# Attention scores on 64-row halves of the array, the softmax bias on VectorE, and one more unit between cast and value product

## The chip, the cores and the metric

The kernel runs on one core of a Trainium2 chip. The metric is the device time of one execution in microseconds (us); for the kernel before it is the median of three runs. One execution was also recorded by the hardware profiler; its timeline counts from the first instruction (0) to the last (1417.7 us).

## The reference

The input is x, 16 x 128 tokens of 256 features, and a context of the same shape. In two steps:

```
q, k, v = heads of layernorm(x) @ Wq + bq, ctx @ Wkv + bkv        (16 heads of 16)
q, k: quantised per head row to -127..127 (symmetric);  v: per column over all keys
attn = softmax(q k^T) over ALL 2048 keys;  attn: quantised per row to 0..255, scale = max/255
x = x + tanh(g_xattn) * ((attn @ v) @ Wp + bp)
h = layernorm(x);  scores = sqrt(softplus(h @ router^T));  top 4 of 32 experts by scores + bias
x = x + tanh(g_ffn) * (sum over the 4 of share * expert(h) + shared_expert(h))
expert(h) = (silu(clip(h Wg)) * clip(h Wu)) Wd,  width 128
```

The batch is flattened for the attention: 2048 queries against 2048 keys in each of 16 heads.

## The kernel before, in words

**Stages.** Setup (to 154 us) normalises x, projects and quantises q, k and v, and turns q and k so that features lie on partitions. Attention follows (to about 1108 us), with the router's work woven in. The routed experts fill the rest.

**Layout.** One head has 16 features, held four times over (the slots of `q4`: three hold parts of a k value, or copies of a q value), so a head takes 64 partitions and a pair of heads 128. kT holds pairs: the even head on partitions 0 to 63, the odd one on 64 to 127. qT before holds one 128x128 tile for each head, with zeros in the other head's 64 partitions, so each score matmul runs over all 128 rows and half of them add nothing. The zeros come from a GpSimd memset of the whole qT (L179), and the halves are copied in by ScalarE (L300, L301, L303) and VectorE (L415). The rounded v lies for a while in the last two tiles of qT, which are cleared again by L186.

**Units.** A unit u is one block of 128 queries (t = u / 16) and one head (h = u % 16): 256 units, 16 to a block. Every engine runs its own loop over i, and works in step i on units at fixed lags:

- TensorE: four score matmuls of 512 keys for unit i into banks 0 and 1 in turn (`pe_scores_max`), for the row maximum; the same four again for unit i-3 into two pairs of banks, for the exponential; sixteen value matmuls (PV, L578) of unit i-7, in two runs of eight. All score matmuls are issued at L541.
- VectorE: four reductions (L817) of unit i, each freeing its bank; after each odd i one reduction over the two units' partial maxima (`umax`, L848).
- GpSimd: the cast (L715) of the turned bytes of unit i-6 to bf16, and after each odd i the bias of two units in two dependent instructions, -scale*max (L742) and + ln 255 (L744).
- ScalarE: two exponentials (L613) of 1024 keys for unit i-3, written as bytes, with row sums.
- SyncE: for each unit a DMA that turns the bytes (L864); now and then it also loads an expert's weights, 384 KB, into the part of qT that is no longer needed.

Each engine's instructions run in the order of the code; semaphores tie the engines. A bank of PSUM is written again once its reader is done (`s_max`, `s_exp`), pT has NB = 3 buffers, a PV waits for its cast (`s_wide`), the cast for the PV three units back (`s_pv`).

**Around a block's end.** After unit 15 of a block its sums are added on GpSimd (L730), inverted on VectorE (L832), bounded on GpSimd (L732) and multiplied onto the output on VectorE (L836). Then 34 slots (four to a step) hold the output projection, the layernorm and the router's logits of the block (`*_post`), mainly small VectorE instructions (Newton steps, L625 to L634). After every fourth block the router's activation runs for four blocks at once on GpSimd (`helper_post`, over 27 slots), and then 16 indirect DMAs from GpSimd (L706), one every 8 slots.

Of the kernel before, what the change touches and what calls it, by code (L numbers as in the profile page):

```python
# [6 lines left out]
ALU = mybir.AluOpType  # L7
# [26 lines left out]
def build(nc, io):  # L34
# [14 lines left out]
    with ExitStack() as ctx:  # L49
# [49 lines left out]
        Q_END, K_END = NT * H * P, NT * H * P + PAIRS * T  # L99
        arena_b = arena[:].bitcast(BF16)  # L100
        qT = arena_b[:, 0:Q_END].rearrange("p (t h q) -> p t h q", t=NT, h=H)
# [27 lines left out]
        vTi = qT[:, NT - 2:NT].rearrange("p t h q -> p t (h q)")  # L129
# [14 lines left out]
        v_mm, v_s, v_round, v_mm4, v_s4, v_gone = (sem(n) for n in ("v_mm", "v_s", "v_round", "v_mm4", "v_s4", "v_gone"))  # L144
        proj, scaled, whole = sem("proj"), sem("scaled"), sem("whole")
        k_full, k_hi, k_rest, k_mid, slots4 = (sem(n) for n in ("k_full", "k_hi", "k_rest", "k_mid", "slots4"))
        turn4, kT_s, q_even, q_odd, q_odd_v = (sem(n) for n in ("turn4", "kT_s", "q_even", "q_odd", "q_odd_v"))
# [4 lines left out]
        def sp_setup():  # L152
            sync.dma_start(x_sb[:], io["x"].rearrange("(n p) d -> p n d", p=P)).then_inc(ld_x, 16)
            for src, dst in ((io["wq"], wq), (io["wkv"], wkv)):
# [5 lines left out]
                           arena[:, 0:E * REGION // P]).then_inc(slots_clear, 16)  # L160

        def pool_setup():
# [16 lines left out]
            gpsimd.memset(arena_b[:, 0:Q_END], 0.0).then_inc(zeroed, 1)  # L179
            for n in range(ITEMS):  # L180
# [36 lines left out]
        def pe_turn_item(n):  # L217
            b = n % 2
            for m in range(2):
# [3 lines left out]
                if 1 <= n <= KEYS:  # L223
                    tensor.wait_ge(kT_s, j - 1)
                elif n > KEYS and m == 0:
                    tensor.wait_ge(q_even, n - KEYS)
                elif n > KEYS:
                    tensor.wait_ge(q_odd, n - KEYS)
                    tensor.wait_ge(q_odd_v, n - KEYS)
# [57 lines left out]
        def act_turn_item(n):  # L287
            for m in range(2):
                j = 2 * n + m
                t = j if n < KEYS else j - NT  # L290
                tb = bank(4 + m).bitcast(BF16).rearrange("p (c t) -> p c t", c=PAIRS)
                scalar.wait_ge(turn4, j + 1)
                if n < KEYS:
                    scalar.copy(kT[:, :, t * P:(t + 1) * P], tb).then_inc(kT_s, 1)
                    continue
                if n == KEYS and m == 0:
                    scalar.wait_ge(slots_clear, 16)
                    scalar.wait_ge(v_gone, 1)
# [47 lines left out]
        def dve_setup():  # L346
# [18 lines left out]
            for n in range(ITEMS):  # L365
# [22 lines left out]
                if n == 1:  # L388
# [8 lines left out]
                    vector.wait_ge(zeroed, 1)  # L397
# [5 lines left out]
                if n > KEYS:  # L403
                    dve_turn_item(n - 1)
            dve_turn_item(ITEMS - 1)
            vector.tensor_scalar(neg_sq[:], sq[:], -1.0, None, ALU.mult).then_inc(sq_ready, 1)

        def dve_turn_item(n):
            t = 2 * n + 1 - NT
            tb = bank(5).bitcast(BF16).rearrange("p (c t) -> p c t", c=PAIRS)  # L410
            vector.wait_ge(turn4, 2 * n + 2)
            if n == KEYS:
                vector.wait_ge(slots_clear, 16)
                vector.wait_ge(v_gone, 1)
            vector.tensor_copy(qT[64:P, t, 1:H:2, :], tb[64:P]).then_inc(q_odd_v, 1)  # L415
# [8 lines left out]
        NW, NP, NB, MR = 3, 4, 3, 8  # L424
# [8 lines left out]
        nb_t = sb("nb_t", [P, MR])  # L433
# [18 lines left out]
        LAG_X, LAG_C, LAG_V = 3, 6, 7  # L452
# [3 lines left out]
        s_mm, s_max, s_two, s_neg, s_bias, s_sc, s_exp, s_pv = (  # L456
            sem(n) for n in ("s_mm", "s_max", "s_two", "s_neg", "s_bias", "s_sc", "s_exp", "s_pv"))
# [81 lines left out]
        def pe_score(out, u, k0):  # L539
# [743 lines left out]
```

## Time and profile before

| what | value |
|---|---|
| median of three runs | 1422.25 us (1421.16 to 1423.25) |
| the profiled execution | 1418.98 us |
| its span, first to last instruction | 1417.7 us |
| setup, to the first umax | 153.9 us |
| attention, first to last umax (128 of them) | 926.7 us |
| last exponentials, casts and PVs | 27.4 us |
| router's end and experts | 310 us |
| mean granted clock of TensorE | 0.87 |

A row of a table by windows gives a stretch, its length, the busy time and the number of instructions of PE, PEld, DVE, ACT and POOL in it, the granted clock, the busy share of the DMA engines and their GB/s. Of the clock, 1.00 is the upper level (2.4 GHz), 0.50 the lower (1.2 GHz), and a value between is a mix of both. A row of a timeline gives start and duration in us, engine, line, operation, output<-input, shape and count; a bracket is the idle time of that engine before it and what ended it. Rows that overlap are merged and counted (x8). PE is TensorE (PEld its weight loads), DVE VectorE, ACT ScalarE, POOL GpSimd. The ends of TensorE's instructions are modelled by the profiler, so distances are taken from starts.

### The profile page before, as it was taken

To read this page: it belongs to the slowest core of one execution; us is meant where nothing else is said; L and a number is where in the kernel's file an instruction comes from. 1 tells how busy PE (TensorE), PEld (TensorE's weight loads), DVE (VectorE), ACT (ScalarE), POOL (GpSimd) and SP (SyncE) were. 2 spreads that over 40 slices of the span, in tenths; PEclk is the share of its full clock that TensorE was granted. 3 is DMA by queue.
4 is the path that set the end of the run, shared out by engine and by line. 5 is a ranking of instruction groups with operands and counts; after the bars stand their busy time and mean duration, and the time that the engine had idled before them with its cause. 6 is when DMAs were issued, how large, how long until landed. Compare 5 with 4: busy or idle time off the path is not lost. (4 is left out here: it accounts for less than half of the span.)

```text
span 1417.7 us, 24071 instructions
## 1 busy us (share of the span) xinstructions
PE 1047.8 (74%) x7908; PEld 587.6 (41%) x7908; DVE 1067.7 (75%) x2375; ACT 810.8 (57%) x1444; POOL 899.2 (63%) x1001
## 2 busy tenths in 40 slices
PE   4978798888876877877678787677775459999810
PEld 2555244444433333433333343333332237888600
DVE  5657899899877887987778798687874459666653
ACT  1446697787765757776476776657675014555200
POOL 8253375575676767667685765867777645555376
PEclk9989799989977989898798998989997569999955
DMA  4000264455433554444343454334544414555344
GB/s 157 0 1 1 45 105 85 91 93 97 92 70 64 79 92 76 90 89 69 75 86 72 81 93 95 68 67 76 89 85 77 149 36 124 164 161 162 104 131 128
DMA packets 306926, 124.83 MB, mean 88 GB/s; under 512 B 278019, under 2 KB 296835, under 8 KB 306548
## 3 DMA queue, kind: packets, MB, share of 16 engines
q1 hardware_dynamic: 296274, 99.94, 34.4%
q0 software_dynamic: 9712, 20.95, 5.8%
q10 hardware_dynamic: 818, 2.39, 0.4%
q8 instruction: 66, 1.08, 0.3%
q14 instruction: 56, 0.46, 0.1%
HBM read 39.16 MB, written 16.96 MB: 40 GB/s over the span
## 5 line engine op out<-in xcount | busy, mean ns | idle before, releaser
L613 ACT ACTIVATE room<-banks,nbias,sq 128x1024 uint8<-128x1024 f32 x512 | 615.3, 1203 | 272.1 <-PE banks L541 266.0
L541 PE MATMUL banks<-arena 128*128 128x512 bf16 x2048 | 615.3, 420 | 156.2 <-DVE hmax L817 149.2
L817 DVE TENSOR_REDUCE hmax<-banks 128x1 f32<-128x512 f32 x1024 | 661.0, 684 | 79.7 <-PE banks L541 71.4
L715 POOL CAST room<-room 128x2048 bf16<-128x2048 uint8 x256 | 478.7, 1893 | 5.7
L541 PEld LDWEIGHTS banks<-arena 128*128 128x128 bf16 x2048 | 172.4, 102 | 421.7 <-DVE hmax L817 317.2
L578 PEld LDWEIGHTS banks<-arena,room 128*128 128x128 bf16 x4096 | 180.5, 100 | 176.5 <-POOL room L715 85.9
L578 PE MATMUL banks<-arena,room 128*128 128x16 bf16 x4096 | 182.3, 171 | 67.1 <-POOL room L715 67.1
L742 POOL TENSOR_TENSOR nb_t<-umax,neg_sq 128x2 f32<-128x2 f32 x128 | 25.0, 195 | 252.8 <-DVE umax L848 190.1
L1193 POOL DMA_INDIRECT room<-x_norm,spare x95 | 93.7, 987 | 69.6 <-PE banks L959 61.7
L1034 ACT ACTIVATE room<-room 128x128 f32<-128x128 f32 x111 | 34.3, 309 | 131.1 <-DVE room L1061 131.1
L979 PE MATMUL banks<-arena,room 128*128 x380 | 100.8, 389 | 0.0
L613 ACT ACTIVATION_READ_ACCUMULATOR room<-banks,nbias,sq 128x1 f32 x512 | 98.6, 193 | 0.0
L1061 DVE TENSOR_SCALAR room<-banks 128x256 f32<-128x256 f32 x111 | 46.9, 423 | 51.9 <-PE banks L979 49.9
L1217 POOL DMA_INDIRECT room<-y_rows,y_i x64 | 61.0, 953 | 37.5 <-DMA y_rows<-room 18.3
L706 POOL DMA_INDIRECT slots<-token,pos_i x64 | 66.7, 1043 | 26.9 <-issue 16.9
L993 PE MATMUL banks<-arena 128*128 (+1 forms) x222 | 72.0, 408 | 13.0 <-DVE arena L1074 13.0
L979 PEld LDWEIGHTS banks<-arena,room 128*128 128x128 f32 x380 | 66.4, 195 | 5.7
L1162 DVE SCALAR_TENSOR_TENSOR x_sb<-room,share,x_sb 128x256 f32<-128x256 f32 x64 | 30.8, 483 | 43.0 <-DMA room<-y_rows,y_i 42.8
L993 PEld LDWEIGHTS banks<-arena 128*128 128x128 f32 x222 | 41.1, 198 | 27.0 <-DVE arena L1074 14.2
L832 DVE RECIPROCAL norm<-norm 128x16 f32<-128x16 f32 x16 | 4.0, 253 | 56.1 <-POOL norm L730 56.1
L1029 ACT COPY room<-banks 128x256 f32<-128x256 f32 x95 | 35.5, 374 | 18.8 <-PE banks L959 18.8
L959 PE MATMUL banks<-ident,room 128*128 128x128 f32 x190 | 37.7, 281 | 5.0 <-DMA room<-x_norm,spare 5.0
(242 smaller groups left out, 1072.4 us busy)
## 6 DMA issues: line engine op xcount, KB each, us to landing
arena<-in_experts SPq DMA_DIRECT2D x33, 384.0 KB, 3.9
y_rows<-room SPq DMA_DIRECT2D x95, 128.0 KB
room<-room SPq DMA_TRANSPOSE x256, 3.0
x2T<-in_ctxT ACTq DMA_DIRECT2D x1, 2048.0 KB, 9.8
x_sb<-in_x SPq DMA_DIRECT2D x1, 2048.0 KB, 14.7
x_norm<-xn SPq DMA_DIRECT2D x16, 128.0 KB, 1.7
out_y<-x_sb SPq DMA_DIRECT2D x16, 128.0 KB, 2.5
room<-x_norm,spare POOLq DMA_INDIRECT x95, 3.2
```

The costliest lines, as they stand in the source:

```text
L541: return tensor.matmul(out, qT[:, t, h, :], kT[:, h // 2, k0:k0 + 512], start=True, stop=True)
L578: ins = tensor.matmul(bank(7)[:, cols], pT[:, v % NB, kt // 2, :, kt % 2], v_int[:, kt, cols], start=(kt == 0), stop=(kt == NT - 1))
L613: scalar.activation(words[:, a % NW, half * (T // 2):(half + 1) * (T // 2)], banks[:, b0:b0 + 2, :].rearrange("p m n -> p (m n)"), ACT.Exp ...
L706: gpsimd.indirect_dma_start(out=io["slots"], out_offset=bass.IndirectOffsetOnAxis(ap=pos_i[:, t, k:k + 1].bitcast(U32), axis=0), in_=token ...
L715: gpsimd.tensor_copy(pT[:, u % NB], bytes_T[:, u % NP]).then_inc(s_wide, 1)
L817: vector.tensor_reduce(hmax[:, u % MR, m:m + 1], bank(j % 2), AX.X, ALU.max).then_inc(s_max, 1)
L959: ins = tensor.transpose(bank(j % 2)[:, c * P:(c + 1) * P], xg[:, g % NX, c * P:(c + 1) * P], ident[:])
L979: ins = tensor.matmul(bank(b)[:, 0:2 * I], src[:, c, :], w, start=(c == 0), stop=(c == C - 1))
L993: tensor.matmul(bank(6 + j % 2)[:, 0:D], hidT[:, j % R, :], w, start=True, stop=True).then_inc(t_down, 1)
L1061: vector.tensor_scalar(gu[:, q, :], bank(b)[:, 0:2 * I], 7.0, -7.0, ALU.min, ALU.max).then_inc(t_clip, 1)
L1193: gpsimd.indirect_dma_start(out=xg[:, g % NX, :], out_offset=None, in_=io["x_norm"], in_offset=bass.IndirectOffsetOnAxis(ap=rows_i[:, g:g ...
L1217: gpsimd.indirect_dma_start(out=yg[:, m % NG, :], out_offset=None, in_=io["y_rows"], in_offset=bass.IndirectOffsetOnAxis(ap=y_i[:, m:m + 1 ...
```

## The change

Scores: qT holds pairs as kT does, without zeros; a score matmul takes 64 partitions of each, the lower half for an even head and the upper for an odd one. Units i and i-3 differ in parity, and the order of issue becomes max, exp, max, exp. The memsets and partial copies of setup go; the zeros for the list of slots get a tile of their own.

Bias: L742 and L744 become one VectorE instruction a unit, issued two units at a time after the second reduction of each even step. The block's sum and bound move from GpSimd to VectorE as well.

Lags: PV works on unit i-8, and pT has four buffers (NB = 4). The cast stays at i-6, and in GpSimd's step it now stands behind two slots of posts and not one. The two runs of eight PVs stay two runs of eight; each now stands behind the second and the fourth pair of scores. Weights fit into the freed half of qT earlier, so more loads come in the second and third block.

```diff
-        qT = arena_b[:, 0:Q_END].rearrange("p (t h q) -> p t h q", t=NT, h=H)
+        qT = arena_b[:, Q_START:Q_END].rearrange("p (t c q) -> p t c q", t=NT, c=PAIRS)
...
-            gpsimd.memset(arena_b[:, 0:Q_END], 0.0).then_inc(zeroed, 1)
+            gpsimd.memset(zeros[:], 0.0).then_inc(zeroed, 1)
...
-                if n == 1 + NT // 4:
-                    gpsimd.wait_ge(v_s4, NT // 4)
-                    gpsimd.memset(vTi, 0.0).then_inc(v_gone, 1)
...
-                if m == 0:
-                    scalar.copy(qT[0:64, t, 0:H:2, :], tb[0:64])
-                    scalar.copy(qT[64:P, t, 1:H:2, :], tb[64:P]).then_inc(q_even, 1)
                 else:
-                    scalar.copy(qT[0:64, t, 0:H:2, :], tb[0:64]).then_inc(q_odd, 1)
+                    scalar.copy(qT[:, t], tb).then_inc(turned_s, 1)
...
-            vector.tensor_copy(qT[64:P, t, 1:H:2, :], tb[64:P]).then_inc(q_odd_v, 1)
...
-        NW, NP, NB, MR = 3, 4, 3, 8
+        NW, NP, NB, MR = 3, 4, 4, 8
-        LAG_X, LAG_C, LAG_V = 3, 6, 7
+        LAG_X, LAG_C, LAG_V = 3, 6, 8
...
-        def pe_score(out, u, k0):
+        def pe_score(out, u, m):
             t, h = divmod(u, H)
-            return tensor.matmul(out, qT[:, t, h, :], kT[:, h // 2, k0:k0 + 512], start=True, stop=True)
+            rows_h = slice(h % 2 * 64, h % 2 * 64 + 64)
+            return tensor.matmul(out, qT[rows_h, t, h // 2, :], kT[rows_h, h // 2, m * 512:(m + 1) * 512],
+                                 start=True, stop=True)
...
+            for kt in range(m // 2 * NT // 2, (m // 2 + 1) * NT // 2):
+                ins = tensor.matmul(bank(7)[:, cols], pT[:, v % NB, kt // 2, :, kt % 2], v_int[:, kt, cols],
+                                    start=(kt == 0), stop=(kt == NT - 1))
...
         def pe_attention():
             for i in range(U + LAG_V):
+                for m in range(4):
                     if i < U:
+                        pe_scores_max(i, m)
+                    if 0 <= i - LAG_X < U:
+                        pe_scores_exp(i - LAG_X, m)
+                    pe_post(4 * i + m)
+                    if i >= LAG_V:
+                        pe_values(i - LAG_V, m)
...
                 pool_post(4 * i)
+                pool_post(4 * i + 1)
                 if 0 <= i - LAG_C < U:
                     pool_widen(i - LAG_C)
-                    gpsimd.tensor_tensor(n, psums[:, t, :, 0], psums[:, t, :, 1], ALU.add).then_inc(n_sum, 1)
-                    gpsimd.tensor_scalar(n, n, 1e-8, None, ALU.max).then_inc(n_max, 1)
-                    gpsimd.tensor_tensor(nb_t[:, two], umax[:, two], neg_sq[:, t, h:h + 2], ALU.mult).then_inc(s_neg, 1)
-                    gpsimd.tensor_scalar(nbias[:, two], nb_t[:, two], LN255, None, ALU.add).then_inc(s_bias, 1)
...
+        def dve_bias(u):
+            t, h = divmod(u, H)
+            if u % 2 == 0:
+                if u >= MR:
+                    vector.wait_ge(s_exp, 2 * (u + 1 - MR) + 2)
+                vector.wait_ge(s_two, u // 2 + 1)
+            vector.tensor_scalar(nbias[:, u % MR:u % MR + 1], umax[:, u % MR:u % MR + 1], neg_sq[:, t, h:h + 1], LN255,
+                                 ALU.mult, ALU.add).then_inc(s_bias, 1)
```

## Rows read from the trace of the kernel before

**Rows 1.** The attention stage as one window, to its last umax.

```profile
153.90:1080.60 926.70, 723.33 (x6248) 351.46 (x6248) 772.20 (x1535) 651.41 (x1048) 629.42 (x712) 0.90 0.45 83
```

**Rows 2.** Blocks by windows, cut at every eighth umax: four of sixteen.

```profile
153.88:196.05 42.17, 38.54 (x304) 17.13 (x304) 40.31 (x72) 37.79 (x60) 25.66 (x28) 0.95 0.49 85
196.05:248.50 52.45, 44.36 (x399) 22.27 (x399) 47.47 (x94) 40.88 (x67) 33.51 (x34) 0.93 0.47 92
...
410.05:482.31 72.26, 50.26 (x405) 23.37 (x405) 51.83 (x112) 41.17 (x65) 53.80 (x77) 0.81 0.36 65
482.31:542.04 59.73, 45.43 (x400) 22.26 (x400) 49.16 (x94) 41.28 (x67) 42.05 (x42) 0.91 0.50 89
```

**Rows 3.** Lines by shape, 154 to 1081 us: count, busy, mean ns, idle before.

```profile
L817 DVE TENSOR_REDUCE hmax<-banks 128x1 f32<-128x512 f32 x1016 | 655.9, 684 | 77.4 <-PE banks L541 69.4 <-DVE small L628 0.3
...
L715 POOL CAST room<-room 128x2048 bf16<-128x2048 uint8 x250 | 467.4, 1893 | 5.4
...
L627 DVE TENSOR_TENSOR small<-small 128x1 f32<-128x1 f32 x45 | 36.5, 811 | 0.0
L744 POOL TENSOR_SCALAR nbias<-nb_t 128x2 f32<-128x2 f32 x127 | 27.6, 217 | 11.3 <-POOL nb_t L742 0.2
L742 POOL TENSOR_TENSOR nb_t<-umax,neg_sq 128x2 f32<-128x2 f32 x128 | 25.0, 195 | 252.8 <-DVE umax L848 190.1 <-ACT room L613 62.3
...
L771 DVE TENSOR_SCALAR xn<-x_sb,mean_var,small 128x256 f32<-128x256 f32 x15 | 15.2, 1013 | 0.0
L632 DVE TENSOR_TENSOR small<-small 128x1 f32<-128x1 f32 x15 | 14.8, 987 | 0.5
...
L630 DVE TENSOR_SCALAR small<-small 128x1 f32<-128x1 f32 x45 | 6.5, 144 | 0.0
...
L832 DVE RECIPROCAL norm<-norm 128x16 f32<-128x16 f32 x15 | 3.8, 253 | 47.7 <-POOL norm L730 47.7
```

**Rows 4.** Timeline of a steady stretch at the upper clock: PE and DVE.

```profile
301.90 1.04 PE L541 MATMUL banks<-arena 128*128 128x512 bf16 x4
...
302.57 0.16 DVE L848 TENSOR_REDUCE umax<-hmax 128x2 f32<-128x8 f32 x1
302.65 4.92 DVE L817 TENSOR_REDUCE hmax<-banks 128x1 f32<-128x512 f32 x8
...
302.77 0.35 PE L578 MATMUL banks<-arena,room 128*128 128x16 bf16 x8
...
307.67 0.16 DVE L848 TENSOR_REDUCE umax<-hmax 128x2 f32<-128x8 f32 x1
```

**Rows 5.** Timeline of PE at the lower clock, working without a pause.

```profile
1070.64 1.87 PE L541 MATMUL banks<-arena 128*128 128x512 bf16 x4
1072.30 0.41 PE L578 MATMUL banks<-arena,room 128*128 128x16 bf16 x8
1072.56 0.74 PE L541 MATMUL banks<-arena 128*128 128x512 bf16 x2
```

**Rows 6.** Timeline in a block with indirect DMAs: POOL, and PE behind it.

```profile
489.79 1.05 POOL L706 DMA_INDIRECT slots<-token,pos_i  x1 [0.28 <-issue]
...
490.86 3.73 POOL L715 CAST room<-room 128x2048 bf16<-128x2048 uint8 x2
...
492.82 0.36 PE L578 MATMUL banks<-arena,room 128*128 128x16 bf16 x8 [1.06 <-POOL room L715]
```

**Rows 7.** Timeline of setup: weight loads for 128 rows, one row, 128 rows.

```profile
121.41 0.73 PEld L212 LDWEIGHTS banks<-wq,xT 128*128 128x128 f32 x4
122.48 0.29 PEld L214 LDWEIGHTS banks<-rows,ones 1*128 1x128 f32 x2 [0.33 <-issue]
123.10 0.73 PEld L212 LDWEIGHTS banks<-wq,xT 128*128 128x128 f32 x4 [0.33 <-issue]
```

**Rows 8.** Lines of setup: a VectorE and a GpSimd instruction.

```profile
L355 DVE TENSOR_SCALAR root_t<-mv 128x16 f32<-128x16 f32 x1 | 8.9, 8873 | 0.0
...
L186 POOL MEMSET arena<- 128x4096 bf16 x1 | 3.5, 3520 | 0.9 <-ACT arena L330 0.9
```

More of the change, by code:

```diff
@@ L222, in pe_turn_item @@
                     tensor.wait_ge(slots4, n + 1)
[L223 to L229, printed above, removed]
+                if n > 0:
+                    tensor.wait_ge(turned_s, j - 1)
                 tb = bank(4 + m).bitcast(BF16)
@@ L293, in act_turn_item @@
                 if n < KEYS:
[L294 to L298, printed above, removed]
-                if m == 0:
-                    scalar.copy(qT[0:64, t, 0:H:2, :], tb[0:64])
-                    scalar.copy(qT[64:P, t, 1:H:2, :], tb[64:P]).then_inc(q_even, 1)
+                    scalar.copy(kT[:, :, t * P:(t + 1) * P], tb).then_inc(turned_s, 1)
                 else:
-                    scalar.copy(qT[0:64, t, 0:H:2, :], tb[0:64]).then_inc(q_odd, 1)
+                    scalar.copy(qT[:, t], tb).then_inc(turned_s, 1)
         def act_setup():
@@ L718, in pool_attention @@
             gpsimd.wait_ge(sq_ready, 1)
+            gpsimd.wait_ge(slots_clear, 16)
             gpsimd.memset(choose[:], SENT)
@@ L842, in dve_attention @@
-                if i < U and i % 2 == 1:
-                    u = i - 1
-                    two = slice(u % MR, u % MR + 2)
-                    if u >= MR:
-                        vector.wait_ge(s_bias, (u - MR) // 2 + 1)
-                    vector.wait_ge(s_max, 4 * u + 8)
-                    vector.tensor_reduce(umax[:, two], hmax[:, two, :], AX.X, ALU.max).then_inc(s_two, 1)
-                dve_post(4 * i + 3)
+                        dve_max(i, m)
+                    if m == 1 and i % 2 == 0 and 2 <= i <= U:
+                        dve_bias(i - 2)
+                        dve_bias(i - 1)
@@ new lines, in dve_attention @@
+                    if last and m == 0:
+                        vector.wait_ge(s_exp, 2 * v + 2)
+                        vector.tensor_tensor(norm[:, t, :], psums[:, t, :, 0], psums[:, t, :, 1], ALU.add).then_inc(n_sum, 1)
+                    elif last and m == 1:
+                        vector.wait_ge(n_sum, t + 1)
+                        vector.reciprocal(norm[:, t, :], norm[:, t, :]).then_inc(n_rec, 1)
+                    elif last and m == 2:
+                        vector.wait_ge(n_rec, t + 1)
+                        vector.tensor_scalar(norm[:, t, :], norm[:, t, :], 1e-8, None, ALU.max).then_inc(n_max, 1)
+                    elif last:
+                        vector.wait_ge(n_max, t + 1)
+                        vector.wait_ge(s_pv, v + 1)
+                        vector.tensor_tensor(
+                            heads_out[:, t, :].rearrange("p (h d) -> p h d", h=H),
+                            bank(7)[:, 0:D].rearrange("p (h d) -> p h d", h=H),
+                            norm[:, t, :].unsqueeze(2).broadcast_to([P, H, HD]), ALU.mult).then_inc(n_out, 1)
@@ L851, in sp_load_weights @@
+                    if m == 3 and i < U and i % 2 == 1:
+                        u = i - 1
+                        two = slice(u % MR, u % MR + 2)
+                        if u >= MR:
+                            vector.wait_ge(s_bias, u - MR + 2)
+                        vector.wait_ge(s_max, 4 * u + 8)
+                        vector.tensor_reduce(umax[:, two], hmax[:, two, :], AX.X, ALU.max).then_inc(s_two, 1)
+                    dve_post(4 * i + m)
         def sp_load_weights(n):
@@ L866, in sp_attention @@
                     if (over > 0 and a % 4 in (1, 3) and a % H > LAG_X and loaded <= E
-                            and (loaded + 1) * FE * 4 <= over * H * P * 2):
+                            and (loaded + 1) * FE * 4 <= (Q_START + over * PAIRS * P) * 2):
                         sync.wait_ge(s_mm, 4 * over * H)
```

124 lines of the change are left out of this document (35 added, 89 removed).

## The prediction, made before the change was run

> **What bounds the kernel now.** I read the table of stages first: attention takes 926.7 us of the span, 3.62 us a unit, and no engine is full in it: VectorE is busy for 83%, TensorE 78%, ScalarE 70%, GpSimd 68% [rows 1]. Cut into blocks of 16 units, the stage shows four kinds [rows 2]. The first block, without any work of a finished one, takes 42.2 us. Six plain blocks take 52 to 55 us. Six blocks in which GpSimd issues indirect DMAs take 52 to 61 us (the last of these counts seven pairs). Three blocks in which GpSimd also computes the router's activation take 72 us, in which VectorE is busy for 52 us and GpSimd for 54 us.
>
> The timeline then says what sets the pace. In a quiet stretch at the upper clock two units take 5.10 us, from one umax to the next, and eight reductions fill 4.92 us of it without a gap, 0.615 each: VectorE paces it [rows 4]. TensorE starts four scores in 0.87 us (0.22 each). Where the clock is at its lower level and TensorE works without a pause, half a unit takes 1.92 us, four scores 1.66 and eight PVs 0.26, so two units take 7.7 us: TensorE paces it [rows 5]. The mean granted clock of 0.90 puts about 185 us of attention at the lower level [rows 1]. Where indirect DMAs are issued, GpSimd's chain closes a loop: umax, L742, L744, DMA, two casts of 3.73 us, and PE waits 1.06 us for the first of them [rows 6]; two units take 6.2 us there. After each block VectorE waits 3.2 us on average for the sum on GpSimd, which stands behind a cast (L832: 47.7 us in 15) [rows 3].
>
> One more cost lies inside VectorE's own time. L627 is an operation on one element a partition, with two inputs in SBUF; it takes 0.15 us, but its mean is 0.81. L632, as small, has a mean of 0.99, and L771, with 256 elements, 1.01. The surplus of the first two is 45 x 0.66 + 15 x 0.83 = 42 us. In the timeline the long ones start while a cast runs, and end with it. L630, as small and with one input in SBUF, stays at 0.144, casts or not [rows 3].
>
> **The change, term by term.**
>
> *Bias on VectorE: +22 us.* 256 instructions more. umax is followed by a reduction 0.08 us later [rows 4], an instruction that waits for nothing costs about 0.09 of VectorE's time, so 256 x 0.09 = 23, less some hidden in waits. A pair goes from 5.10 to 5.3. Lower bound 0.05 each (+13), upper bound the whole 0.144 of L630 [rows 3] plus a wait (+45). On GpSimd 25.0 + 27.6 us of work go, and the wait for umax (252.8 us of idle time before L742) with them [rows 3]. Who waited behind L742 were the casts.
>
> *GpSimd's chain, six blocks: -27 us.* They stand 5 us above plain ones on average. Without L742 and L744 GpSimd needs 3.73 + 1.05 + about 0.3 = 5.1 us for two units [rows 6], less than VectorE's 5.3, and it no longer starts behind umax. PV one unit later gives a late cast 2.6 us of cover, more than the 1.06 us that PE waits. I take 4.5 of the 5 in each. Lower bound of the gain: a third of it, if the DMAs and not the loop are to blame.
>
> *Three blocks with the activation: -30 us.* 72.3 against 52.5 for a plain one [rows 2]. The activation's instructions on GpSimd stay, some 20 us more of busy time than in a plain block [rows 2], in 27 slots, seven of its 16 steps, which last 18 us and need 13 for casts: GpSimd stays the bound there; what goes is two or three pairs of bias instructions, the wait for umax, and one unit's lag of cover. 10 us each, of 20; bounds 4 and 16.
>
> *The block's sum on VectorE: -17 us.* 47.7 us of waiting go, of which the blocks above already hold some; I count 38. New on VectorE are L730 and L732, 15 times 0.4 us, and L730 has two inputs in SBUF, as L627 has: with casts running 70% of the time, a start inside one waits 0.95 on average, 15 x 0.7 x 0.95 = 10; the bound's instruction may wait as well, 5. 38 - 6 - 10 - 5 = 17. Bounds 5 and 30.
>
> *Scores in halves: -13 us and, by a slower clock, +18 us.* At the upper clock the scores are hidden behind VectorE already. Two scores at once take 0.22 where two took 0.44, so half a unit costs TensorE 2 x 0.22 + 0.2 and two changes between 64 and 128 rows. The nearest rows of such a change are in setup: four weight loads for 128 rows are followed 1.07 us later by loads for one row, where four of these steps take 0.87, and two of those by 0.62 where two take 0.44; each change costs 0.18 to 0.20, and the load waits 0.33 for "issue" [rows 7]. They are f32 loads; for bf16 I take 0.15, with 0.10 and 0.20 as bounds. Then 0.94 us a half unit, against 1.33 on VectorE: hidden. At the lower clock it is 2 x 0.42 + 0.26 + 0.3 to 0.4 = 1.4 to 1.5, or 5.6 to 6.1 for two units where it was 7.7. About 60 of the 185 us are paced so, and lose a fifth: -13. But the clock follows how busy TensorE is: 0.95 in the block where it is busy for 91% of the time, 0.81 where for 70% [rows 2]. With half the score time its share falls to some 60%, so I expect about 0.75 in attention. Then half of the quiet pairs, about 32, take 5.9 in place of 5.3: +18.
>
> Here the Trainium skill speaks against the change: TensorEngine Tiling (Array Packing), Key Properties, says that changing the tiling mode drains TensorE; this order changes it four times a unit. It gives no price. TensorE: Matmul & The Clock Gate, Measured speedup vs the span model, has 3.07x for four row tiles; an estimate from it, 77% of the ideal, makes a pair of halves 0.28 us, which VectorE's pace hides as well at the upper clock.
>
> *Setup: -6 us.* L355, 16 elements, takes 8.87 us, until the 27 us memset on GpSimd is over [rows 8]; after it the transposes wait for xn, some 2 us of TensorE's. L186, 3.5 us plus 0.9 of wait, lies in GpSimd's chain of the key items [rows 8], and I count 3. The last copy of q saves 1. Bounds 2 and 9. *The end: +1*, one unit's lag more, with casts that are done earlier. Extra weight loads in the second and third block come from SyncE's queue between two turns; a cast has two units of room, and I cost them at nothing (up to 2 us each for ten, +20, if that room is gone).
>
> Sum: +22 - 27 - 30 - 17 - 13 + 18 - 6 + 1 = -52 us. From the profiled execution's 1419.0 that is 1367. That execution lies 3 us below the median, so I give 1370.
>
> **Rivals.**
>
> *A. TensorE stays at the lower clock (15%).* For it: its busy share at the upper clock falls towards one half, less than in any block now [rows 2]. Against: at 1.4 us in a half unit of 1.5 it would be nearly full, and full is what brings the clock back. Then 64 quiet pairs take up to 6.1 (+38 - 18) and the f32 products after each block double (15 x 1.5): +43, 1413 us.
>
> *B. The port makes it slower (8%).* The bias instruction waits for casts as L627 does. 128 pairs x 0.7 x 0.95 = +85: 1455 us. It decides from 52 us on, 60% of those pairs. For it: two of its operands come from SBUF, umax and neg_sq. Against: L630 never waits [rows 3]; but its scalars are constants in the instruction.
>
> *C. GpSimd's excess stays (15%).* The activation and the DMAs bound their blocks by GpSimd's own time, and lags change nothing: 45 of the 57 us are not won, 1415 us.
>
> *D. The halves don't run at once (7%).* Then TensorE's share and clock stay, and lower-clock pairs take 7.7 plus four changes; the terms -13 + 18 become +10: 1375 us.
>
> *E. More is won (15%).* The clock stays at 0.9 and GpSimd's work is fully covered: 18 + 20 + 10 less, 1322 us.
>
> **Numbers.** The likeliest, with 40%, is 1370. 1310 to 1415 takes in A, C, D and E to their centres and leaves out B. A measurement of this kernel can tell 0.2%, 3 us, from no change: faster 0.89, same 0.02, slower 0.09.
>
> **What the profile after would show.** Quiet pairs of 5.3 us between umax, eight reductions and two bias instructions of 0.09 each (B: mean over 0.5). Starts of a max score and an exp score within some ns (D: 0.22). Granted clock near 0.75 in attention (A: under 0.6). The six blocks near the plain ones' length, and the three near 62 (C: 57 and 70). L832 waits for nothing. Starts of the PVs 0.1 to 0.2 later than the scores' end. What would make me wrong is above all TensorE at the lower clock with changes of more than 0.2: then it is the pace everywhere.

## The result: 3.4% slower, and the profile after

| kernel | median us | runs | profiled span | granted clock |
|---|---|---|---|---|
| before | 1422.75 | 1421.16 to 1423.86 | 1417.7 | 0.870 |
| changed | 1469.39 | 1465.71 to 1476.39 | 1469.6 | 0.604 |

The ratio is 1.0335, 95% interval 1.0293 to 1.0376: slower by 47 us, where 52 less were forecast, and 54 us above the upper end of the range. Attention answers to [rows 1]: 982.7 us where it was 926.7. Blocks cut at every eighth umax answer to [rows 2]. The columns are those of [rows 1]; under the windows stands the line of the profile's page with the granted clock, in tenths, in forty slices of the span.

```profile
148.53:1131.25 982.72, 808.84 (x6212) 300.08 (x6212) 838.51 (x1816) 663.91 (x1045) 572.00 (x427) 0.50 0.44 78
```

```profile
148.53:194.68 46.15, 43.44 (x288) 12.80 (x287) 43.09 (x88) 39.39 (x60) 24.50 (x13) 0.50 0.44 80
194.68:254.15 59.47, 51.48 (x400) 19.25 (x400) 51.52 (x112) 41.92 (x67) 30.29 (x16) 0.50 0.58 100
...
432.50:506.37 73.87, 51.89 (x405) 19.66 (x405) 58.08 (x131) 41.91 (x67) 53.62 (x63) 0.50 0.36 64
506.37:567.53 61.16, 51.47 (x400) 19.26 (x400) 52.91 (x112) 41.92 (x67) 37.91 (x24) 0.50 0.45 72
```

```profile
PEclk9988555555555555555555555555555569999955
```

TensorE falls to its lower level (0.50, 1.2 GHz) as attention begins and stays there to its end, though it is busy for 51.5 of the 59.5 us of the second block: 87%, where before [rows 2] 85% went with 0.93. Over the whole of attention it is busy for 82%, where I had forecast some 60%. A plain block now costs as much as one with indirect DMAs.

The lines, by shape, answer to [rows 3]:

```profile
L773 DVE TENSOR_REDUCE hmax<-banks 128x1 f32<-128x512 f32 x1017 | 668.0, 684 | 103.1 <-PE banks L515 81.3 <-DVE small L720 0.4
...
L781 DVE TENSOR_SCALAR nbias<-umax,neg_sq 128x1 f32<-128x1 f32 x254 | 41.2, 204 | 0.0
L483 PE MATMUL banks<-wp,hT_t 128*128 128x256 f32 x60 | 36.6, 713 | 1.4
...
L803 DVE TENSOR_SCALAR norm<-norm 128x16 f32<-128x16 f32 x15 | 12.6, 842 | 0.0
L797 DVE TENSOR_TENSOR norm<-psums 128x16 f32<-128x16 f32 x15 | 7.2, 482 | 0.0
L746 DVE TENSOR_SCALAR w<-w 128x128 int32<-128x128 int32 x3 | 5.6, 1880 | 15.9 <-POOL w L635 15.9
```

The bias (L781) never waits for a cast: its mean is 0.20 and its longest 0.21 us. Its price in a pair is 0.19 to 0.21 (below). The f32 output projection (L483) takes 713 ns, 403 before. In a quiet stretch TensorE takes 1.44 us for half a unit, and VectorE waits for it; four scores take 1.12 us from their start to that of the PVs, where four full-height ones took 1.66 at this level [rows 5]. That they overlap is shown by e3 below.

```profile
311.30 0.38 PE L545 MATMUL banks<-arena,room 128*128 128x16 bf16 x8
311.62 1.19 PE L515 MATMUL banks<-arena 64*128 64x512 bf16 x4
312.74 0.38 PE L545 MATMUL banks<-arena,room 128*128 128x16 bf16 x8
313.06 1.21 PE L515 MATMUL banks<-arena 64*128 64x512 bf16 x4
```

### The profile page after: what moved, and what is told of

It reads as the page before. It is cut to its first block and busy times, and to the rows that moved or that the text cites. A ratio compares the mean times of both kernels' runs of the same rounds, so it can differ in the third digit from the quotient of the medians.

```text
span 1469.6 us, 24046 instructions
## 1 busy us (share of the span) xinstructions
PE 1138.8 (77%) x7908; PEld 537.7 (37%) x7908; DVE 1120.2 (76%) x2655; ACT 815.3 (55%) x1436; POOL 810.6 (55%) x712
## 5 line engine op out<-in xcount | busy, mean ns | idle before, releaser
L773 DVE TENSOR_REDUCE hmax<-banks 128x1 f32<-128x512 f32 x1024 | 672.5, 684 | 107.7 <-PE banks L515 85.7
L515 PE MATMUL banks<-arena 64*128 64x512 bf16 x2048 | 608.7, 605 | 167.2 <-DVE hmax L773 158.3
L688 POOL CAST room<-room 128x2048 bf16<-128x2048 uint8 x256 | 483.7, 1893 | 347.5 <-DMA room<-room 175.8
L515 PEld LDWEIGHTS banks<-arena 64*128 64x128 bf16 x2048 | 105.5, 101 | 420.2 <-DVE hmax L773 397.1
L545 PEld LDWEIGHTS banks<-arena,room 128*128 128x128 bf16 x4096 | 159.7, 107 | 239.9 <-issue 208.0
L545 PE MATMUL banks<-arena,room 128*128 128x16 bf16 x4096 | 195.9, 177 | 17.2 <-POOL room L688 17.2
L1163 POOL DMA_INDIRECT room<-x_norm,room x95 | 93.6, 985 | 70.8 <-PE banks L929 63.3
L1187 POOL DMA_INDIRECT room<-y_rows,arena x64 | 61.0, 954 | 37.5 <-DMA y_rows<-room 18.3
L781 DVE TENSOR_SCALAR nbias<-umax,neg_sq 128x1 f32<-128x1 f32 x256 | 41.5, 204 | 0.0
L483 PE MATMUL banks<-wp,hT_t 128*128 128x256 f32 x64 | 38.7, 711 | 1.9 <-ACT hT_t L565 0.5
```

Of the source, the lines that this page charges most:

```text
L515: return tensor.matmul(out, qT[rows_h, t, h // 2, :], kT[rows_h, h // 2, m * 512:(m + 1) * 512], start=True, stop=True)
L545: ins = tensor.matmul(bank(7)[:, cols], pT[:, v % NB, kt // 2, :, kt % 2], v_int[:, kt, cols], start=(kt == 0), stop=(kt == NT - 1))
L688: gpsimd.tensor_copy(pT[:, u % NB], bytes_T[:, u % NP]).then_inc(s_wide, 1)
L773: vector.tensor_reduce(hmax[:, u % MR, m:m + 1], bank(j % 2), AX.X, ALU.max).then_inc(s_max, 1)
L1163: gpsimd.indirect_dma_start(out=xg[:, g % NX, :], out_offset=None, in_=io["x_norm"], in_offset=bass.IndirectOffsetOnAxis(ap=rows_i[:, g:g ...
L1187: gpsimd.indirect_dma_start(out=yg[:, m % NG, :], out_offset=None, in_=io["y_rows"], in_offset=bass.IndirectOffsetOnAxis(ap=y_i[:, m:m + 1 ...
```

## The experiments

All are timed against the kernel before on the same chip (medians of it 1421.7 to 1424.0). "Changed" is the kernel after the change. This table is worked out from windows between umax as in [rows 2], in us: "first" is the first block, "plain" sums the same six blocks in each kernel, "DMA" the six with indirect DMAs (the last of them to its seventh pair), "activation" the three with the router's activation. e5 and e10 have one edit each, and from e13 on each row adds one to the row above.

| kernel | median us | first | plain | DMA | activation | clock of the run |
|---|---|---|---|---|---|---|
| before | 1422 | 42.2 | 322.3 | 346.3 | 216.1 | 0.870 |
| e5 lags | 1386.4 | 42.3 | 309.3 | 325.8 | 213.1 | 0.868 |
| e10 bias | 1374.8 | 44.0 | 315.9 | 318.2 | 208.2 | 0.867 |
| e13 lags, bias | 1379.5 | 44.0 | 315.0 | 319.9 | 210.7 | 0.868 |
| e17 and sum | 1398.3 | 44.0 | 323.7 | 332.5 | 208.8 | 0.865 |
| e1 and order | 1412.9 | 43.8 | 330.3 | 332.9 | 209.9 | 0.869 |
| changed: and halves | 1469.4 | 46.1 | 360.9 | 354.4 | 221.4 | 0.604 |

**e1: full-height scores, all else changed** (qT and its setup as before).

```diff
-            return tensor.matmul(out, qT[rows_h, t, h // 2, :], kT[rows_h, h // 2, m * 512:(m + 1) * 512],
+            return tensor.matmul(out, qT[:, t, h, :], kT[:, h // 2, m * 512:(m + 1) * 512],
```

> Keeps the bias on VectorE, the lags, the four buffers and the order max, exp, max, exp of the changed kernel; the scores go over all 128 rows again, qT with its zeros and the setup as before. Theory (the halves keep TensorE at the lower clock, and that is what the change costs): granted clock in attention back to about 0.9, quiet pairs of 5.3 us, and the other terms of the prediction show alone: 1419 + 22 - 27 - 30 - 17 = 1367 us, within 25. Rival (the other edits, order or lags, cost the time): near 1470.

Measured: 1412.92 us (1411.19 to 1415.39), ratio 0.9924 (0.9905 to 0.9943). Halves, with the setup and the weight loads that go with them, cost 57 us: attention grows by 66, and begins 10 earlier. But the other edits, which I had at 51 of gain, win 11. Its attention as a window, and the line of the reductions, which answers to L773 above:

```profile
158.13:1074.91 916.78, 746.61 (x6210) 322.59 (x6209) 831.36 (x1816) 651.26 (x1045) 572.63 (x427) 0.90 0.46 84
```

```profile
L803 DVE TENSOR_REDUCE hmax<-banks 128x1 f32<-128x512 f32 x1017 | 654.6, 681 | 47.7 <-PE banks L540 38.3
```

The clock is back at 0.90. Of the 66 us, 55 are VectorE's idle time before its reductions (103.1 against 47.7).

**e2: halves only**, on the kernel before: the same two lines the other way, with the setup and TensorE's order of issue of the changed kernel.

```diff
+            rows_h = slice(h % 2 * 64, h % 2 * 64 + 64)
+            return tensor.matmul(out, qT[rows_h, t, h // 2, :], kT[rows_h, h // 2, m * 512:(m + 1) * 512],
```

> The kernel before with the 64-row halves, their setup and the order max, exp, max, exp alone; bias and sums on GpSimd, PV at i-7, three buffers. Theory: clock 0.5 through attention, quiet pairs of 5.7 us, and GpSimd's loop is as it was, so slower than the changed kernel by up to the 74 - 22 us of the other terms: about 1520 us. Rival (the halves are not the cause): 1420 to 1440 with a clock near 0.9.

Measured: 1487.61 us (1483.89 to 1489.68), ratio 1.0448 (1.0425 to 1.0472), clock 0.601: 64 us slower, and halves bring the low clock by themselves. The 64 hold the new order of issue, which costs 15 to 21 (below). I had expected 1520.

**e3: no overlap.** Units i and i-4 have one parity, so max and exp scores use the same half of the array.

```diff
-        LAG_X, LAG_C, LAG_V = 3, 6, 8
+        LAG_X, LAG_C, LAG_V = 4, 7, 9
```

> The changed kernel with lags 4, 7 and 9 in place of 3, 6 and 8: units i and i-4 have heads of the same parity, so the max and the exp score use the same 64 rows and can't run at once. It tells two readings of the low clock apart. Theory 1 (the clock follows the time in which TensorE streams at all): that time is back to what it was, so the clock rises to about 0.85, quiet pairs take 5.3 us, total 1400 us. Theory 2 (the clock follows how much of the array works, rows counted): clock stays at 0.5, four scores in a row take 1.7 us, quiet pairs 8.2 us, total over 1650 us.

Measured: 1687.93 us (1683.5 to 1693.15), ratio 1.1865 (1.1830 to 1.1900). A timeline of its TensorE, and attention as a window:

```profile
300.88 1.88 PE L515 MATMUL banks<-arena 64*128 64x512 bf16 x4
302.69 0.38 PE L545 MATMUL banks<-arena,room 128*128 128x16 bf16 x8
```

```profile
146.25:1342.70 1196.45, 1158.43 (x6189) 397.83 (x6189) 873.00 (x1816) 661.68 (x1040) 573.36 (x427) 0.50 0.33 64
```

Four scores take 1.81 us from their start to the PVs, 1.12 in the changed kernel: the halves do overlap there. And TensorE, busy for 97% with half-height scores, still shows 0.50, as theory 2 had it.

**e4 and e11: fillers.** Four 256-column matmuls a unit whose results are used by nobody, 128 rows high in e4, 64 in e11, ahead of the first PVs and behind the last:

```diff
+        def pe_filler(v, n):
+            for _ in range(n if v < U - 1 else 0):
+                tensor.matmul(bank(7)[:, D:2 * D], kT[:, 0, 0:P], v_int[:, 0, :], start=True, stop=True)
```

(e11: `kT[0:64, 0, 0:P], v_int[0:64, 0, :]`)

> The changed kernel with four more matmuls in each unit over all 128 rows, 256 columns each, into unused columns of bank 7 beside the PVs (two ahead of the first PV, two behind the last, none of these after a block's last unit); their result is not used. At the lower clock they cost TensorE 0.85 us a unit, at the upper 0.43. Theory (the clock falls for want of work and all else is hidden): clock near 0.9, quiet pairs 5.3 us, total 1350 to 1390 us. Rival (the changes between 64 and 128 rows are the cost, the clock is a side show): slower than the changed kernel by up to 100 us.

> The changed kernel with the four extra 256-column matmuls a unit of e4_filler at the same places, but each on 64 rows of its operands and not on 128; their results are used by nobody. Columns and instructions are those of e4_filler (clock 0.82, 1427 us). Theory 1 (rows at work count for the granted clock): the clock stays under 0.65 and the time is that of the changed kernel or above it, 1465 to 1490 us, ratio to before 1.03 to 1.05. Theory 2 (columns, instructions or TensorE's busy time count): clock near 0.82, 1425 to 1435 us, ratio 1.00 to 1.01.

Measured: e4 1427.45 us (1424.77 to 1430.77), ratio 1.0027 (1.0008 to 1.0045); e11 1558.15 us (1554.54 to 1563.52), ratio 1.0951 (1.0929 to 1.0974), more than I expected: at the lower clock the fillers lengthen TensorE's quiet pair from 5.74 to 6.83 us. Attention as a window, e4, then e11:

```profile
142.90:1087.50 944.60, 750.57 (x7177) 333.62 (x7177) 831.43 (x1818) 657.57 (x1045) 572.42 (x427) 0.81 0.46 82
```

```profile
152.03:1225.05 1073.02, 970.48 (x7176) 403.71 (x7176) 843.00 (x1816) 664.53 (x1045) 572.21 (x427) 0.50 0.40 72
```

The same instructions and columns: 0.81 with full-height ones, 0.50 with half-height ones; the changes between 64 and 128 rows are as many in both. More work on TensorE saves 42 us in e4, though not the 80 to 120 that I had expected with a clock near 0.9.

**e12: one run of sixteen PVs**, two changes between 64 and 128 rows a unit in place of four.

```diff
-            if m % 2 == 0:
+            if m != 3:
...
-            for kt in range(m // 2 * NT // 2, (m // 2 + 1) * NT // 2):
+            for kt in range(NT):
```

> The changed kernel with the sixteen PV matmuls of a unit in one run behind its last pair of scores, in place of eight and eight: two changes between 64 and 128 rows a unit, not four. Theory 1 (TensorE paces the stage at the lower clock and each change costs it 0.1 to 0.15 us): 512 changes fewer are worth up to 50 to 75 us of TensorE's time; some 40% of it is on the path: 20 to 30 us, 1440 to 1450 us, ratio to before 1.015. Theory 2 (changes are nearly free, the lower clock alone costs the time): within 5 us of the changed kernel, ratio 1.030 to 1.036. The granted clock stays at its lower level in both, 0.60 to 0.62 on average.

Measured: 1481.39 us (1475.62 to 1486.31), ratio 1.0406 (1.0383 to 1.0429): slower than the changed kernel, which neither theory had. TensorE and then VectorE in a quiet stretch:

```profile
187.06 1.04 PE L515 MATMUL banks<-arena 64*128 64x512 bf16 x4
188.45 1.21 PE L515 MATMUL banks<-arena 64*128 64x512 bf16 x4 [0.35 <-DVE hmax L773]
189.59 0.59 PE L545 MATMUL banks<-arena,room 128*128 128x16 bf16 x16
190.12 1.04 PE L515 MATMUL banks<-arena 64*128 64x512 bf16 x4
```

```profile
187.70 2.68 DVE L773 TENSOR_REDUCE hmax<-banks 128x1 f32<-128x512 f32 x4 [0.34 <-PE banks L515]
```

A unit takes 3.06 us, 0.35 of it waiting; without them it is 2.71, against 2 x 1.44 = 2.88. By this, two changes cost 0.17, about 0.09 each: an estimate, since two runs of PVs also became one. But sixteen PVs in a row keep the next max score from VectorE, which has two banks of them, and then TensorE waits in turn. So e12 does not clear the changes. Four of them are 0.35 of the 2.88 us of a quiet unit, more than the 0.23 by which it stands above VectorE's 2.65 in e1; without them VectorE would set the pace there even at the lower clock.

**e5: lags and NB alone**, on the kernel before (some buffers used later share room, so that the fourth pT fits).

```diff
-        NW, NP, NB, MR = 3, 4, 3, 8
+        NW, NP, NB, MR = 3, 4, 4, 8
-        LAG_X, LAG_C, LAG_V = 3, 6, 7
+        LAG_X, LAG_C, LAG_V = 3, 6, 8
```

> The kernel before with NB = 4 and PV one unit later (LAG_V = 8), and the later buffers placed as in the changed kernel so that the fourth pT fits; bias, sum and bound stay on GpSimd, scores stay 128 rows high. Theory 1 (a late cast is what lengthens the six blocks with indirect DMAs, and one unit more of room covers it): those six blocks go from 57.7 us on average to about 54, plain ones stay at 52 to 55 and the three with the activation near 72; 1400 us, ratio to before 0.984 (0.980 to 0.990). Theory 2 (the loop through umax, L742 and L744 on GpSimd is what lengthens them, whatever the lag of PV): no block changes by more than 0.5 us, 1422 us, ratio 0.998 to 1.002. The blocks of full-height scores with all of the other edits are in e1_full_rows: 333 us for the six against 346 before.

Measured: 1386.42 us (1385.12 to 1389.93), ratio 0.9761 (0.9744 to 0.9777). The six DMA blocks lose 20.5 us and come to 54.3 each, as theory 1 had it; plain ones lose 13 as well, which neither theory had.

**e10: the bias alone**, on the kernel before: L742 and L744 go, dve_bias of the diff comes.

```diff
+                    if half == 0 and i % 2 == 0 and 2 <= i <= U:
+                        dve_bias(i - 2)
+                        dve_bias(i - 1)
```

> The kernel before with the bias alone moved to VectorE as in the changed kernel; PV at i-7, three pT buffers, sum and bound on GpSimd, scores 128 rows high. Theory 1 (the bias is 24 us of pure cost, the six blocks with indirect DMAs are cured by the lag and the fourth buffer alone): 1422 + 24 = 1446 us, less at most 5; ratio 1.013 to 1.018. Theory 2 (taking L742 and L744 from GpSimd cures those blocks by itself, as the prediction had it): quiet pairs 5.30 us, the six blocks 55 to 56 us and not 58, total 1422 + 24 - 15 = 1431 us, ratio 1.004 to 1.009.

Measured: 1374.84 us (1370.51 to 1376.04), ratio 0.9661 (0.9643 to 0.9679). Both theories were far off. A quiet pair costs 5.32 where it was 5.11, as expected, and yet 47 us go. VectorE's reductions and its line that waits for the block's sum, in e10, answer to L817 and L832 of [rows 3]:

```profile
L807 DVE TENSOR_REDUCE hmax<-banks 128x1 f32<-128x512 f32 x1017 | 655.8, 682 | 35.4 <-PE banks L541 28.1 <-issue 0.5
...
L834 DVE RECIPROCAL norm<-norm 128x16 f32<-128x16 f32 x15 | 3.7, 248 | 15.1 <-POOL norm L730 15.1
```

The wait for the sum falls from 47.7 to 15.1 us, and the wait for scores, the larger part, from 69.4 to 28.1. Without L742 and L744 GpSimd no longer waits for umax. That its casts then run earlier, so that the PVs hold up fewer scores and the sum behind a cast is there in time, is how I read both; no run splits the two. The lags alone (e5) take 33 us from the wait for scores, but leave that for the sum at 42.0.

**e13: lags and bias**, e10 with the diff of e5.

```diff
+        NW, NP, NB, MR = 3, 4, 4, 8
+        LAG_X, LAG_C, LAG_V = 3, 6, 8
```

> e10_bias_only with NB = 4 and LAG_V = 8: lags and bias of the changed kernel; sum and bound on GpSimd, TensorE's order and the 128-row scores of before. Theory 1 (bias and lags cure the same waits, and the bias then only costs VectorE its 24 us): near e5_lags_only plus 10 to 24, 1396 to 1410 us, ratio 0.982 to 0.992, and e1_full_rows (1413) is explained by them. Theory 2 (each cures something of its own; what takes the gain back in e1_full_rows is the sum on VectorE and the order): 1360 to 1375 us, ratio 0.957 to 0.967.

Measured: 1379.53 us (1375.46 to 1380.73), ratio 0.9688 (0.9667 to 0.9709), between the theories: bias and lags cure the same waits, so that together they win no more than the bias alone.

**e6, e15, e17: the sum on VectorE and the order of issue.** e15 is e5 with the sum and its bound on VectorE, and with GpSimd's cast behind two slots of posts, as in the changed kernel; e6 is e15 with TensorE's new order; e17 is e1 with the old one, and so e13 with the edits of e15.

```diff
+                    if last and m == 0:
+                        vector.wait_ge(s_exp, 2 * v + 2)
+                        vector.tensor_tensor(norm[:, t, :], psums[:, t, :, 0], psums[:, t, :, 1], ALU.add).then_inc(n_sum, 1)
```

> e1_full_rows with the bias back on GpSimd as L742 and L744: full-height scores, lags and NB of the changed kernel, the block's sum and bound on VectorE. Theory 1 (the bias costs VectorE 0.19 us in each pair, as between 5.11 us for a quiet pair before and 5.30 in e1_full_rows): 128 x 0.19 = 24 us less than e1_full_rows, less what a later bias gives back to the loop of GpSimd in six blocks (up to 9): 1395 us, ratio to before 0.981. Against e5_lags_only the sum on VectorE is worth what is left of 47.7 us of waits after 15 x 1.0 + 15 x 0.5 us of its own waits for casts: about 10 to 20 us less than e5_lags_only. Theory 2 (the sum on VectorE only turns one wait for GpSimd into others, the ones at the shared port): equal to e5_lags_only within 4 us.

> e6_lags_and_sum (1390 us) with TensorE's order of issue of the kernel before (max, exp, exp, post, max, PVs), so that against e5_lags_only (1386 us) only the sum, its bound and GpSimd's place of the cast differ. Theory 1 (TensorE's new order costs nothing at the upper clock): 1386 to 1394 us, within 4 us of e6. Theory 2 (the order costs something and the sum on VectorE wins something, which cancel): 1370 to 1380 us.

> e1_full_rows (1413 us) with TensorE's order of issue of the kernel before: max, two exp scores, post, max, eight PVs; in e1 and the changed kernel the post and the PVs follow one another between two max scores. Theory 1 (the order makes VectorE wait for a max score that stands behind a post's f32 products and the PVs; e6 against e15 gave 21 us for it): 1385 to 1395 us, ratio 0.974 to 0.981. Theory 2 (the order costs little beside a bias on VectorE, and the sum on VectorE is what takes the gain back): 1405 to 1413 us, ratio 0.988 to 0.994. If the sum still won its 18 us beside the bias, it would be 1360 us, ratio 0.957.

Measured: e15 1368.58 us (1367.66 to 1372.78), ratio 0.9619 (0.9600 to 0.9638); e6 1390.07 (1386.86 to 1395.83), 0.9781 (0.9757 to 0.9806); e17 1398.25 (1393.90 to 1405.79), 0.9827 (0.9801 to 0.9853). With the bias on GpSimd the sum on VectorE wins 18 us (e15 against e5); with the bias on VectorE it costs 19 (e17 against e13). There only some 17 us of waiting for the sum are left to win (16.4 in e13), and VectorE's idle time in attention falls by 7 alone, from 86 to 79, since it waits more for scores and for `choose`. The lines in e17 are

```profile
L823 DVE TENSOR_TENSOR norm<-psums 128x16 f32<-128x16 f32 x15 | 20.4, 1363 | 0.0
...
L829 DVE TENSOR_SCALAR norm<-norm 128x16 f32<-128x16 f32 x15 | 7.6, 506 | 0.0
```

28 us of VectorE for work that takes 0.21 and 0.25 each on GpSimd. The later place of the cast is part of both steps and was not tried alone. TensorE's new order costs 21 us (e6 against e15) and 15 (e1 against e17); of the 12.5 between the two profiles of the latter, attention holds 8, and 4 lie ahead of it, where the kernels are the same. TensorE after a block's end in e1, and then in e13:

```profile
250.16 0.63 PE L520 MATMUL banks<-wr,x2T 128*128 128x32 f32 x4 [0.53 <-ACT x2T L596]
250.62 0.35 PE L573 MATMUL banks<-arena,room 128*128 128x16 bf16 x8
250.83 1.02 PE L540 MATMUL banks<-arena 128*128 128x512 bf16 x4
```

```profile
243.25 0.63 PE L521 MATMUL banks<-wr,x2T 128*128 128x32 f32 x4
243.72 1.03 PE L541 MATMUL banks<-arena 128*128 128x512 bf16 x4
244.58 0.35 PE L578 MATMUL banks<-arena,room 128*128 128x16 bf16 x8
```

In e1 a post's f32 products and eight PVs stand between two max scores; in e13 a max score follows the post at once. VectorE waits 0.81 us for it in e1 and 0.21 in e13.

**e7: small products**, on e1: the products of the inverse square root on one element a partition with the second factor as scalar operand.

```diff
-                then(alu.tensor_tensor(t1, y, y, ALU.mult))
+                then(alu.tensor_scalar(t1, y, y, None, ALU.mult))
```

> e1_full_rows with the nine products of the inverse square root on one element a partition (L630, L631, L635, L637 in that kernel) written as tensor_scalar with the second factor as the scalar operand in place of tensor_tensor; same arithmetic. Theory 1 (an instruction with two tensors from SBUF waits for GpSimd's cast, 45 x 0.37 + 45 x 0.32 + 30 x 0.50 = 46 us in e1_full_rows, and VectorE paces the kernel there): the three lines fall to a mean of 0.14 to 0.16 us, and 25 to 45 us go: 1380 us, ratio to before 0.97. Theory 2 (these waits lie where VectorE would wait for the scores or for GpSimd anyway): the means fall as well, but the time stays within 5 us of e1_full_rows: ratio 0.989 to 0.994. Theory 3 (the size of the operands and not their number makes an instruction wait): the means stay.

Measured: 1372.85 us (1369.85 to 1375.52), ratio 0.9654 (0.9635 to 0.9674): 40 us less than e1. Two of the lines in e1, then in e7:

```profile
L630 DVE TENSOR_TENSOR small<-small 128x1 f32<-128x1 f32 x45 | 23.6, 525 | 0.0
...
L637 DVE TENSOR_TENSOR small<-small 128x1 f32<-128x1 f32 x30 | 19.8, 660 | 1.0
```

```profile
L632 DVE TENSOR_SCALAR small<-small 128x1 f32<-128x1 f32 x45 | 9.1, 203 | 0.0
...
L642 DVE TENSOR_SCALAR small<-small 128x1 f32<-128x1 f32 x30 | 6.4, 214 | 1.1
```

The Trainium skill, SBUF — State Buffer, Who interferes with whom, says that a VectorE instruction with at most one input in SBUF, outside some faster modes, does not contend with GpSimd, and that one with two contends with a GpSimd instruction that reads SBUF; these lines and L781 agree. By theory 1 I had expected 25 to 45 us.

**e8: late hand-over**, on e1: the activation's steps from 19 on eight steps later, from 29 on twelve.

```diff
+                if g < len(GROUPS) - 2 and o >= 19:
+                    o = max(o - 8, 18)
+                    if o >= 29:
+                        o = max(o - 4, 28)
```

> e1_full_rows with the steps of the router's activation from step 19 on standing eight steps (two units) later in all engines' orders, and those from step 29 on another four, in the first three groups only; nothing else is moved. Theory 1 (three blocks take 70 us and not 55 because VectorE stands in its fixed order before an instruction whose input GpSimd delivers late: 18.0 us of waiting for w in three, 4.5 for choose): 15 to 22 us go, the three blocks fall to 63 to 65 us; 1394 us, ratio to before 0.979. Theory 2 (GpSimd's own time is the bound in these blocks, as rival C has it): the wait passes to the PVs and scores behind late casts, blocks stay at 69 to 70 us, ratio 0.990 to 0.994.

Measured: 1382.31 us (1379.42 to 1387.19), ratio 0.9726 (0.9706 to 0.9746): 31 us less than e1, where theory 1 had 15 to 22, and the three blocks take 60.8 and not 70. The instruction in question in e1, then its line in e8:

```profile
435.23 1.88 DVE L776 TENSOR_SCALAR w<-w 128x128 int32<-128x128 int32 x1 [6.03 <-POOL w L663]
```

```profile
L780 DVE TENSOR_SCALAR w<-w 128x128 int32<-128x128 int32 x3 | 0.6, 213 | 0.0
```

**e9, e14, e18, e16: the parts together.** e9 is e5 with the edits of e7 and e8, e14 adds the bias on VectorE, e18 the sum as well; e16 is the changed kernel with the edits of e7 and e8. The diffs are those above.

> e5_lags_only with the nine small products of e7_small_products and the late hand-over of e8_late_hand_over: full-height scores, bias, sum and bound on GpSimd as in the kernel before. e7 took 40 us from e1_full_rows and e8 30 us. Theory 1 (the two costs lie in different places and add up): 1386 - 40 - 30 = 1316 us, 1310 to 1330, ratio to before 0.926. Theory 2 (with the bias on GpSimd its chain in the activation blocks becomes the bound once VectorE no longer waits, and the ports' waits are hidden behind it): the three blocks stay above 65 us and the time is 1340 to 1350 us.

> e9_best_of_parts (1325 us) with the bias on VectorE. Theory 1 (in it VectorE paces nearly everywhere, so the bias costs its 0.19 to 0.21 us a pair and frees nothing): 1325 + 20 = 1345 us, ratio 0.946. Theory 2 (the bias on GpSimd still lengthens pairs in which it stands behind casts and DMAs): 1310 to 1325 us, ratio 0.92 to 0.932.

> e14_best_with_bias (1308 us) with the block's sum and bound on VectorE as well. The sum won 18 us in e15 against e5. Theory 1 (the wait of the sum for a cast on GpSimd is still there, 3 us after each block): 1290 to 1300 us, ratio 0.907 to 0.914. Theory 2 (beside the bias on VectorE the sum and the bound wait for casts themselves and win nothing): 1305 to 1320 us, ratio 0.918 to 0.928.

> The changed kernel (1469 us) with the nine small products as tensor_scalar and the late hand-over. In e1_full_rows, with the same edits but full-height scores, the two took 40 and 30 us. Theory 1 (the waits for casts and for GpSimd lie on VectorE in the changed kernel as well): 45 to 70 us go, 1400 to 1425 us, ratio 0.985 to 1.00. Theory 2 (at the lower clock TensorE is the bound wherever VectorE gets faster): 15 to 30 us, 1440 to 1455 us, ratio 1.013 to 1.024. The granted clock stays at 0.60 to 0.62 in both.

Measured: e9 1324.56 us (1320.21 to 1325.17), ratio 0.9307 (0.9291 to 0.9322); e14 1308.14 (1306.86 to 1310.50), 0.9192 (0.9174 to 0.9210); e18 1337.46 (1332.41 to 1342.46), 0.9399 (0.9376 to 0.9421); e16 1408.65 (1401.61 to 1417.79), 0.9913 (0.9884 to 0.9943). The two costs nearly add up (62 us off e5, where they took 40 and 31 from e1) and have nothing to do with the change; at the lower clock they are still worth 61 us. The bias on VectorE wins 16 us even in e14, and the sum there costs 29, which neither theory of e18 had. e14 is the best: 114 us under the kernel before.

## Why the prediction was wrong

The steps over e13, e17 and e1 to the changed kernel split the 99 us between forecast and result:

| step of the sum | forecast | measured |
|---|---|---|
| bias, GpSimd's chain, activation blocks, end | 22 - 27 - 30 + 1 = -34 | -43 (e13) |
| the sum on VectorE, the cast's place | -17 | +19 (e17 less e13) |
| TensorE's order of issue | not costed | +15 (e1 less e17) |
| halves, clock, setup | -13 + 18 - 6 = -1 | +57 (changed less e1) |

*The clock* failed first. The step is "the clock follows how busy TensorE is", from which came 0.75 in attention and the terms -13 + 18; and with it "full is what brings the clock back", which held rival A at 15%. In the kernel before there is such a place: from 233.2 to 236.6 us TensorE was busy without a pause at 0.50, and then the clock rose to 1.00.

```profile
233.20:236.60 3.40, 3.39 (x24) 1.43 (x23) 3.03 (x6) 1.29 (x2) 0.85 (x1) 0.50 0.52 116
236.60:240.00 3.40, 3.26 (x38) 1.97 (x36) 2.98 (x7) 3.06 (x6) 1.68 (x3) 1.00 0.19 39
```

It did not hold for half-height scores: TensorE was 87% busy in a block, 97% in e3, and stayed at 0.50. Rival A happened, and its price was too small: with it halves come to -13 + 38 + 23 = 48 us in attention, and they cost 66. Its quiet pairs were sized well (5.74, forecast 5.6 to 6.1), and so was half a unit at the lower clock (1.44, forecast 1.4 to 1.5). But there are 29 such pairs and not 64, and against e1 they make 29 x (5.74 - 5.30) = 13 of the 66 us. The rest is in the pairs after a block's end, where I had 1.5 us for a block; a plain block lost 5.1 in all. The pair with the output projection alone grows by 1.9 us, from 6.46 to 8.36 in the second block: its f32 products take 0.71 and not 0.40 each, and VectorE waits for the scores behind them. What the other pairs of the posts lose was not split. That the low clock comes of the matmuls' height is shown by e4 against e11. The changes of mode add to its price (e12), but do not bring it: e4 and e11 have the same number.

*The sum* failed by double counting, in a way I had not seen: the wait of 47.7 us [rows 3] was one of GpSimd's chain, and the bias's move takes 33 of it away by itself (e10). What stayed was the price at VectorE, 28 us where I had 6 + 10 + 5. Beside a bias on GpSimd the sum wins 18 (e15 less e5), close to my -17; but its wait there is 42 where I counted 38, and its price at VectorE 30 and not 21, so that the match is in part luck.

*The order of issue* I read only for its changes of mode, and put at nothing what now stands ahead of a max score: a post's f32 products and eight PVs, for which VectorE waits 0.81 us and not 0.21. That is +15 to +21.

*The bias* was right as a price in the pair (0.19 to 0.21, forecast 0.2) and rival B is false, its mean is 0.20. *GpSimd's chain* was right in sum: the six blocks lost 26 us in e13 (forecast 27). But its reasons were not two halves of one cure; either edit does most of it, the lags 20 and the bias 28. *The activation blocks* lost 5 us and not 30. I took GpSimd for the bound there, and so did rival C; e8 shows that a fixed order was, in which VectorE stands before a step that GpSimd has not finished. *Overlap* (rival D): the halves do overlap. *Setup* was right, at the upper bound: the first umax stands at 142.9 to 152.0 us in the seven kernels with the new setup, 147.1 on average, and at 153.9 to 158.1 in the thirteen with the old one, 156.0 on average; 9 us, forecast 6 with bounds 2 and 9.

## What to carry to other kernels

Before a matmul is cut to half its rows, look at whether TensorE's clock hangs on it: the time that overlap gives can be lost to the clock in every other product of the stage, the f32 ones above all. A wait that a profile puts down to one instruction belongs to the queue ahead of it; price its removal after the other edits to that queue, not beside them. Where VectorE paces and GpSimd casts, first write small products of two tensors with one factor as scalar operand, and let an engine's fixed order reach an instruction only when the engine that feeds it has had time.

## What the runs showed of the hardware

I had not expected that 64-row matmuls could fill 97% of TensorE's time and leave its clock at 1.2 GHz all through 1196 us (e3), nor that four unused full-height matmuls a unit would save 42 us (e4). In the full-height scores half of the rows hold zeros, and the clock is 0.90 (e1). A change between 64- and 128-row matmuls costs, as an estimate from e12, about 0.09 us at the lower clock, less than the 0.15 taken from f32 weight loads [rows 7]. Of the two-tensor instructions it was every size that waited for casts, one element (up to 2.15 us in e1) or 16; with one input in SBUF one-element ones did not, while `norm` with 16 elements (L829 of e17) did: 0.15 us where it starts outside a cast, 0.61 to 1.43 where it starts inside one, and then the two end together. What decides between these last two was not tried.
